# Half of a shared expert chunk moved in front of the expert tiles, other banks for the last values, another order of the output chunks

## The edit

In both ffn layers steps 0 and 1 of the shared expert's chunk 3 run in front of the expert tiles, and steps 2 and 3 stay behind them. In the preparation the values of chunk 3 go to the first two banks of chunk 2's half (`value_banks`), so they wait for the eviction of chunk 2's values and no longer for the last rest; they run between the dots of chunks 1 and 2, ScalarE evicts them ahead of the last two middle parts, and GpSimd copies the first two tiles' `nsd` ahead of chunk 3's last two low parts. At the end of attn_b TensorE multiplies output chunks 0 and 1 before it transposes chunk 3.

```diff
@@ -312,6 +312,10 @@
             first = 4 * ((c + 1) % 2)
             return range(first, first + 4)
 
+        def value_banks(c):
+
+            return chunk_banks(min(c, NC - 2))[0:2]
+
         block = ctx.enter_context(nc.Block())
 
 
@@ -665,12 +669,15 @@
                 for k in range(KI):
                     shared_step(2, k)
 
+                shared_out(2, KI - 1)
+                for k in range(2):
+                    shared_step(NC - 1, k)
+
                 pe.wait_ge(f_slots[f].sem, f_slots[f].item(0))
                 turn_in(0, 0)
-                shared_out(2, KI - 1)
                 step(0, 0, word, 0, 0)
 
-                pe.wait_ge(f_res[f].sem, f_res[f].item(2))
+                pe.wait_ge(f_hid[f].sem, f_hid[f].item((NC - 1) * KI + 1))
                 step(0, 1, word, 0, 1)
                 with pe.Fori(0, (SLOT_TILES - 2) // 4) as i:
                     word = load_word(pe, i * 4)
@@ -680,7 +687,9 @@
                 for s in range(2 + (SLOT_TILES - 2) // 4 * 4, SLOT_TILES + 1):
                     step(0, s, word, SLOT_TILES - 4, s)
 
-                shared(NC - 1)
+                for k in range(2, KI):
+                    shared_step(NC - 1, k)
+                shared_out(NC - 1, KI - 1)
 
             if last_phase >= 2:
                 ffn(0, 1)
@@ -703,9 +712,12 @@
 
                 def values(c):
 
-                    pe.wait_ge(b_rest.sem, b_rest.item(4 * c + 3))
+                    if c == NC - 1:
+                        pe.wait_ge(b_tokv.sem, b_tokv.item(2 * c - 1))
+                    else:
+                        pe.wait_ge(b_rest.sem, b_rest.item(4 * c + 3))
                     for n in range(4 * c, 4 * c + 4):
-                        for ahead, bank in zip(range(2), chunk_banks(c)):
+                        for ahead, bank in zip(range(2), value_banks(c)):
                             ins = nc.tensor.matmul(PS[:, bank, n % 4 * D:(n % 4 + 1) * D],
                                                    xT[:, n * P + ahead:(n + 1) * P + ahead], W[:, W_BV:W_BV + D],
                                                    start=True, stop=True)
@@ -727,10 +739,12 @@
                     values(c - 2)
                     project_chunk(c)
                 values(NC - 2)
-                for c in range(NC - 1):
-                    dots(c)
-                dots(NC - 1)
+                dots(0)
+                dots(1)
                 values(NC - 1)
+                dots(2)
+                dots(3)
+                pe.wait_ge(b_rest.sem, b_rest.item(4 * NC - 1))
                 pe.wait_ge(b_tokv.sem, b_tokv.item(2 * NC - 1))
                 pe.wait_ge(b_nsd.sem, b_nsd.item(0))
 
@@ -859,19 +873,28 @@
                     step(last, k, last * BODY + k)
 
 
-                for n in range(NT):
-                    if n % 4 == 0:
-                        pe.wait_ge(t_on.sem, t_on.item(n + 3))
-                    ins = nc.tensor.transpose(PS[:, n // 4, (n % 4) * P:(n % 4 + 1) * P], on[:, n], ident)
-                    if n % 4 == 3:
-                        ins.then_inc(b_on_turn.sem, 1)
-                for n in range(NT):
-                    if n % 4 == 0:
-                        pe.wait_ge(b_on_col.sem, b_on_col.item(n // 4))
-                    ins = nc.tensor.matmul(PS[:, 4 + n // 4, (n % 4) * P:(n % 4 + 1) * P], onT[:, n * P:(n + 1) * P],
-                                           W[:, W_BO:W_BO + D], start=True, stop=True)
-                    if n % 4 == 3:
-                        ins.then_inc(b_out.sem, 1)
+                def turn_chunk(c):
+
+                    pe.wait_ge(t_on.sem, t_on.item(4 * c + 3))
+                    for n in range(4 * c, 4 * c + 4):
+                        ins = nc.tensor.transpose(PS[:, c, (n % 4) * P:(n % 4 + 1) * P], on[:, n], ident)
+                    ins.then_inc(b_on_turn.sem, 1)
+
+                def output_chunk(c):
+
+                    pe.wait_ge(b_on_col.sem, b_on_col.item(c))
+                    for n in range(4 * c, 4 * c + 4):
+                        ins = nc.tensor.matmul(PS[:, 4 + c, (n % 4) * P:(n % 4 + 1) * P], onT[:, n * P:(n + 1) * P],
+                                               W[:, W_BO:W_BO + D], start=True, stop=True)
+                    ins.then_inc(b_out.sem, 1)
+
+                for c in range(NC - 1):
+                    turn_chunk(c)
+                output_chunk(0)
+                output_chunk(1)
+                turn_chunk(NC - 1)
+                for c in range(2, NC):
+                    output_chunk(c)
 
             if last_phase >= 3:
                 attention()
@@ -1126,8 +1149,10 @@
                     if s_min is None or s_min >= 1:
                         out_rows(s - 1)
 
+                add_shared(2)
+                for k in range(2):
+                    hidden_step(NC - 1, k)
                 columns(0, 0)
-                add_shared(2)
                 for s in range(2):
                     expert_step(0, s, s)
                 with dve.Fori(0, (SLOT_TILES - 2) // 4) as i:
@@ -1138,7 +1163,7 @@
 
                 def finish(c):
 
-                    for k in {0: (0, 1), 1: (2,), 2: (3,)}.get(c, ()):
+                    for k in {0: (2, 3)}.get(c, ()):
                         hidden_step(NC - 1, k)
                     if c == NC - 1:
                         add_shared(c)
@@ -1357,8 +1382,8 @@
 
                     nc.scalar.copy(wnow[:, k, 0:2 * INTER], w12[:, e, 0:2 * INTER]).then_inc(e_wgate[f].sem, 1)
 
-                def shared_gelu(c, word=None):
-                    for k in range(KI):
+                def shared_gelu(c, word=None, parts=range(KI)):
+                    for k in parts:
                         n = c * KI + k
                         act.wait_ge(f_gate[f].sem, f_gate[f].item(n))
                         act.wait_ge(f_hid[f].sem, f_hid[f].spare(n, 2))
@@ -1370,6 +1395,7 @@
                     shared_gelu(c)
                 act.wait_ge(f_experts[f].sem, f_experts[f].item(0))
                 shared_gelu(NC - 2, load_word(act, 0))
+                shared_gelu(NC - 1, parts=range(2))
 
                 def gelu(s, k):
                     act.wait_ge(e_gate[f].sem, e_gate[f].item(s))
@@ -1389,7 +1415,7 @@
                     gelu(s, s)
                     if s + 2 < SLOT_TILES:
                         place_weights(s + 2, (s + 2) % 4, expert_of(word, s + 2 - (SLOT_TILES - 4)))
-                shared_gelu(NC - 1)
+                shared_gelu(NC - 1, parts=range(2, KI))
 
             if last_phase >= 2:
                 ffn(0, 1)
@@ -1405,6 +1431,12 @@
                 def middle(c, t):
                     act.wait_ge(b_rest.sem, b_rest.item(4 * c + t))
                     nc.scalar.copy(part(c, t, 1), rests[:, c % 2, t]).then_inc(b_mid.sem, 1)
+
+                def evict_values(c):
+                    act.wait_ge(b_tok.sem, b_tok.item(c))
+                    for bank, dst in zip(value_banks(c), (vals, vnext)):
+                        nc.scalar.copy(dst[:, 4 * c:4 * c + 4].rearrange("p n d -> p (n d)"), PS[:, bank])\
+                            .then_inc(b_tokv.sem, 1)
 
                 for c in range(NC + 1):
                     if c < NC:
@@ -1417,13 +1449,13 @@
                         if c >= 2:
                             act.wait_ge(b_prods.sem, b_prods.item(c - 2))
                         nc.scalar.copy(keyf[:, c % 2, 0:CH], PS[:, key]).then_inc(b_keyf.sem, 1)
+                    if c == NC:
+                        evict_values(c - 1)
                     if c > 0:
                         middle(c - 1, LOW)
                         middle(c - 1, UP)
-                        act.wait_ge(b_tok.sem, b_tok.item(c - 1))
-                        for bank, dst in zip(chunk_banks(c - 1), (vals, vnext)):
-                            nc.scalar.copy(dst[:, 4 * c - 4:4 * c].rearrange("p n d -> p (n d)"), PS[:, bank])\
-                                .then_inc(b_tokv.sem, 1)
+                    if 0 < c < NC:
+                        evict_values(c - 1)
                     if c < NC:
                         act.wait_ge(b_turned.sem, b_turned.item(2 * c))
                         nc.scalar.copy(part(c, LOW, 0), PS[:, low_]).then_inc(b_hi.sem, 1)
@@ -1464,8 +1496,11 @@
                         par = ((k - HG) // HG) % 2
                         nc.scalar.activation(esm[:, par, 1], esm[:, par, 0], ACT.Exp).then_inc(t_exp.sem, 1)
 
-                for k in range(4):
-                    act_unit(0, k, k)
+                act_unit(0, 0, 0)
+                act_unit(0, 1, 1)
+                act.wait_ge(b_low.sem, b_low.item(4 * NC - 1))
+                act_unit(0, 2, 2)
+                act_unit(0, 3, 3)
                 with act.Fori(0, UNITS // BODY - 1) as i:
                     for k in range(4, BODY + 4):
                         act_unit(i, k)
@@ -1530,8 +1565,17 @@
                              keyf[:, :, CH:CH + 1]):
                     nc.gpsimd.memset(edge, 0.0).then_inc(b_edge.sem, 1)
 
```

(17 more changed lines are left out.)

## What the kernel has to compute

```python
def geglu(x, w1, w2, w3):
    return jax.nn.gelu(x @ w1, approximate=False) * (x @ w2) @ w3      # 128 -> 512 -> 128

x = x + attn_a(layernorm(x))          # a gated linear recurrence over time
x = x + ffn(layernorm(x))
x = x + attn_b(layernorm(x))
x = x + ffn(layernorm(x))             # the same weights

# ffn: a shared expert for all tokens, and one of 8 experts for each
shared = geglu(xf, w1s, w2s, w3s)
idx = jnp.argmax(xf @ Wg, axis=-1)
for e in range(8):
    y = geglu(xf, W1[e], W2[e], W3[e])
    final = final + jnp.where((idx == e)[:, None], y, 0.0)
return shared + final

# attn_b: 16 heads of 8, relative positions
scores = (Q @ K.T + u @ K + rel_shift(Q @ r.T + v @ r.T)) / sqrt(8)
out = softmax(scores) @ V
return out @ Wo + bo
```

## Where the time went without the edit

| | |
|---|---|
| median of 3 runs | 582.44 us (578.22 to 583.1) |
| profiled execution | 578.09 us, span 576.3 us |
| mean granted TensorE clock | 0.951 |
| PE busy | 502.0 us (87%) |
| DVE busy | 375.6 us (65%) |
| ACT busy | 345.1 us (60%) |
| POOL busy | 178.7 us (31%) |

### Profiler output for the unedited kernel

How to read it: one execution, slowest core, us unless ns; L and a number is a source line. 1 busy time by engine, 2 the same in 40 slices (tenths; PEclk the granted TensorE clock), 3 DMA queues, 4 the chain that set the end, 5 groups by cost and what they waited for, 6 DMA issues and landing times. The chain is left out here.

```text
span 576.3 us, 14177 instructions
## 1 busy us (share of the span) xinstructions
PE 502.0 (87%) x4474; PEld 374.0 (65%) x4475; DVE 375.6 (65%) x953; ACT 345.1 (60%) x721; POOL 178.7 (31%) x280
## 2 busy tenths in 40 slices
PE   2999747897999997676999999999996899799997
PEld 1422126454999984355777777777775456799994
DVE  4599967363344437794898998999984382344444
ACT  5411028522455535884899999999995723355531
POOL 0277730046133340265022222322221027033330
PEclk9999977799899999995899999999999799899999
DMA  8990000001311108266943234224000001311105
GB/s 288 361 178 0 0 2 1 1 29 47 53 41 41 38 10 180 87 209 224 320 138 96 74 113 134 62 77 137 2 2 2 1 18 52 49 44 43 41 11 146
DMA packets 79502, 48.27 MB, mean 84 GB/s; under 512 B 11284, under 2 KB 75722, under 8 KB 79460
## 3 DMA queue, kind: packets, MB, share of 16 engines
q1 hardware_dynamic: 76968, 43.58, 26.8%
q0 software_dynamic: 2496, 4.22, 2.3%
HBM read 32.11 MB, written 16.58 MB: 84 GB/s over the span
## 5 line engine op out<-in xcount | busy, mean ns | idle before, releaser
L1443 ACT ACTIVATE xT<-PS,nmax 128x256 f32<-128x256 f32 x256 | 103.2, 522 | 6.8 <-DVE nmax L1234 6.4
L1232 DVE TENSOR_REDUCE mxs<-PS 128x4 f32<-128x1024 f32 x64 | 78.4, 1224 | 2.2
L1518 POOL DMA_INDIRECT token_out<-arena,slot_ids x46 | 45.2, 983 | 101.9 <-DVE arena L1110 99.8
L1450 ACT COPY arena<-PS 128x512 f32<-128x512 f32 x128 | 72.8, 660 | 0.3 <-PE PS L806 0.2
L1377 ACT ACTIVATE arena<-PS 128x512 f32<-128x512 f32 x46 | 27.5, 597 | 74.2 <-PE PS L629 74.2
L806 PE MATMUL PS<-C,xT 128*128 128x128 f32 x512 | 69.3, 278 | 2.3 <-ACT arena L1450 1.4
L1117 DVE TENSOR_TENSOR arena<-arena,PS 128x512 f32<-128x512 f32 x46 | 31.6, 688 | 58.2 <-PE PS L636 53.2
L806 PEld LDWEIGHTS PS<-C,xT 128*128 128x128 f32 x512 | 57.2, 142 | 8.8 <-ACT arena L1450 3.6
L1512 POOL DMA_INDIRECT slot_rows<-xn,slotu x32 | 31.1, 971 | 82.7 <-DVE slotu L1065 73.6
L1229 DVE COPY_PREDICATED PS<-msk,PS 128x512 f32<-128x512 uint8 x64 | 44.4, 693 | 17.9 <-POOL nsd_now L1559 7.6
L1503 POOL TENSOR_TENSOR arena<-arena 128x512 f32<-128x512 f32 x32 | 40.4, 1267 | 38.1 <-DVE arena L954 34.4
(11 more groups left out here) (150 smaller groups left out, 887.5 us busy)
## 6 DMA issues: line engine op xcount, KB each, us to landing
arena<-query_parts SPq DMA_DIRECT2D x96, 128.0 KB
query_parts<-arena SPq DMA_DIRECT2D x12, 384.0 KB, 3.3
w<-w_dram SPq DMA_DIRECT2D x2, 2048.0 KB, 14.0
arena<-key_parts SPq DMA_DIRECT2D x24, 128.0 KB
slot_rows<-crow SPq DMA_DIRECT2D x2, 1483.5 KB, 11.6
arena<-slot_rows SPq DMA_DIRECT2D x46, 64.5 KB, 1.8
w3t<-w_dram SPq DMA_DIRECT2D x8, 256.0 KB, 6.3
arena<-token_out SPq DMA_DIRECT2D x8, 256.0 KB, 3.6
```

Of the source, the lines that this page charges most:

```text
L1232: nc.vector.tensor_reduce(mxs[:, k % 2], main, AX_X, ALU.max).then_inc(s_max.sem, 1)
L1443: nc.scalar.activation(pr[:, k % 2, a], main[:, a], ACT.Exp, scale=SCALE, bias=nmax[:, (k // HG) % 2, h:h + 1]).then_inc(s_exp.sem, 1)
L1450: nc.scalar.copy(prT[:, k % 2, 2 * a:2 * a + 2].rearrange("p a t -> p (a t)"), PS[:, 5 + a])\
L1518: pool.indirect_dma_start(token_out[:, :], bass.IndirectOffsetOnAxis(ap=slot_ids[:, s:s + 1], axis=0), er[:, s], None, bounds_check=TOK - ...
```

## Timing with the edit

Faster: a run takes 1.5% less time than it did.

The kernel after takes 571.32 us (median of 4 runs, 571.01 to 573.79), against 581.8 us (578.22 to 583.1) for the kernel before in the same comparison. The ratio of the runs is 0.985, 95% interval [0.9816, 0.9884]: 1.5% or 8.7 us faster; the medians lie 10.5 us apart. The forecast was 572.5 us, with 567 to 578 as its range.

What follows compares the result with a forecast made beforehand. Four stretches were taken to bound the end in turn, each with another limit; 5.2 us (both expert layers) + 3.5 (preparation) + 1.7 (output) = 10.4 of 582.4 us, so about 572; predicted 572.5 us, between 567 and 578.

Steps and rivals of the forecast that it cites:

- four stretches: Stretches said to bound the end in turn, each with another limit: expert layers 5.2 us, preparation 3.5 us, output 1.7 us.
- The moved steps fill TensorE's idle stretch: Ahead of the expert tiles: moved shared work fills the 4.21 us gap; first tile no later, up to 0.7 us earlier.
- The steps moved are as long as the gap: Ahead of the expert tiles: the two moved shared steps, 4.32 us, with chunk 2's product ahead of them fill the gap.
- At the end of the kernel 2.6 us come back: Second layer's tail: only five VectorE additions remain behind the returning rows' DMA, ending at 571.0 instead of 573.58 us.
- At the end of the first ffn layer two VectorE multiplications leave the chain: First layer's tail, VectorE's chain behind the DMA: two multiplications of about 0.69 us leave it, 1.4 us.
- The last values start sooner in other banks: Preparation: values begin near 259.5 instead of 262.43 us, first pick near 266: 3.5 us, or 2 at the lower clock.
- The slower side: Attention's 64 units: engines fall into step worse, 0.2 us each, 13 us against 10, ending at 585 us; slower with 0.04.
- Output chunks 0 and 1 ahead of chunk 3: Output stage: last bias about 2 us earlier and these chunks first, against VectorE's 3.07 us of idling: 1.7 us.

## Review

### Why the prediction was right, and which of its terms were mis-sized

The forecast, 572.5 us with a gain of 10.4 us from four stretches, came out: 571.32 us, ratio 0.985 [0.9816, 0.9884]. The main cause of the gain, by time, is the move of two steps of the shared expert's fourth chunk in front of the expert tiles: with that part alone the kernel took 575.93 us against 580.26 (ratio 0.9918, 4.8 us, by the interval 2.9 to 6.7). Over the traces that is, on average, 0.95 us in the tiles of each of the two layers, and in the trace of that kernel 2.1 us at the end and 0.8 us at the end of the first ffn layer. The new banks and order of the preparation alone gave 2.8 us (ratio 0.9952, by the interval 1.5 to 4.1, so that the order of the two parts is not certain), and the other order of the output chunks 1.7 us by the trace; it was not run alone. Together that is 9.3 us, near the measured 8.7. That the sum came so near is in part luck, as its misses have both signs: the preparation gave 1.0 to 1.4 us more than its term, the end of the kernel 0.5 to 0.8 us less, and of the 1.4 us at the first layer's end nothing was left in the trace of the kernel after.

- *The moved steps fill TensorE's idle stretch of 4.2 us ahead of the expert tiles, and the first tile starts up to 0.7 us earlier, as TensorE no longer restarts slowly.* The mechanism was right, its size too small; the idle stretch was 4.21 us in the first layer and 3.91 in the second. From chunk 2's last product but one to the last product of the last tile, eight layers of four kernels with an empty gap took 71.96 to 73.62 us (mean 72.7); six layers with the moved steps took 71.67 to 71.82 (mean 71.8): 0.95 us a layer on average, and 0.1 to 1.95 from trace to trace. It is won inside the first tiles and hardly at their start: the first tile's gate products began 7.13 to 7.56 us into this stretch without the moved steps and 7.21 to 7.25 us with them. The reason is the clock: in the 7.8 us in which the first tiles run the granted clock was 0.64 to 0.83 in the eight layers and 1.00 in the six. Of the eight, those at 0.78 to 0.83 took 71.96 to 72.64 us and those at 0.64 and 0.65 took 73.27 to 73.62, and a tile's gate products took up to 1.92 us (the 1.2 GHz level) instead of 1.06 (the 2.4 GHz level). It was shown apart from the moved work: four useless products in each gap of the kernel before, with nothing moved, gave a ratio of 0.9927 [0.9897, 0.9957], and clock 1.00 in the first tiles. So filling the gap was worth nearly as much as the move (4.2 against 4.8 us, with intervals that overlap). The Trainium skill, "TensorE: Matmul & The Clock Gate", section "Why this matters for your kernels", advises against idle gaps between bursts of matmuls, as the gate falls back to half rate; the 1.92 against 1.06 us agree. The Trainium skill, the same page, section "What's actually happening", says that the number of slow matmuls at the start of one kernel differs from run to run; the 71.96 to 73.62 us of the same work show a spread of this kind behind a gap in the middle.
- *The steps moved are as long as the gap.* Nearly, and a little too long. With useless products in the gap TensorE took up the first tile's transpose 5.36 and 5.00 us into the stretch, as soon as the rows were there; with the moved steps it was at 6.32 us, still busy with them. This fits the stretch of 71.8 us with the steps and of 71.06 and 70.59 us with the useless products, which ended before the rows came.
- *At the end of the kernel 2.6 us come back, as five VectorE additions stay behind the DMA.* It was 1.8 to 2.1: from the first to the last addition 5.37 us before, 3.29 to 3.55 with the moved steps. The rows of a chunk land one load after another, and in the kernel after VectorE waits 0.20 and 0.52 us for later chunks, which the forecast took to be there.
- *At the end of the first ffn layer two VectorE multiplications leave the chain, 1.4 us.* From the first to the last of the additions there it was 1.2 us (8.22 us before, 6.99 after), and from the last tile's last product to the last addition 15.40 to 15.70 us in five kernels without the moved steps and 14.40 to 14.73 in three with them. The preparation behind it took this back in the kernel after: from that addition to chunk 2's values it was 28.74 us instead of 27.98. What the forecast left out there is the clock: the projection of chunk 2 took 4.29 us at a granted clock of 0.65, not 2.81 at 1.00, and VectorE waited 1.05 us for it. The 6 us for which TensorE now idles ahead of the preparation do not decide this. With the moved steps alone it idles as long (6.01 us), and the projection took 2.81 us; with six useless products in that idle stretch it took 4.37 us; and in the kernel before with useless products ahead of its tiles, where TensorE idles 2.16 us, it took 4.72 us. What decides where the slow stretch falls stays open. The mean clock does not tell its price: from the last tile to chunk 2's values it was 0.88 both in a trace that took 42.14 us and in one that took 43.23 us, against 0.96 and 43.38 us before.
- *The last values start sooner in other banks, the first pick (VectorE's first masking of scores) comes 3.5 us earlier.* It came 4.5 to 4.9 us sooner (14.25 us behind chunk 2's values before, 9.35 and 9.77 with the new order), as the values ran at full clock (2.03 us, not 3.79), and the dots' result came 0.56 us later, not 1.5. Both moves were needed: the banks without GpSimd's earlier copies left 14.27 us, the copies without the banks 12.85, and of the latter's 1.4 us some 0.85 go with a higher clock in that trace (0.76 against 0.50 from the last values to the first pick), as in the kernel before the scores ended only 0.55 us ahead of the pick. Of the 4.5 us the time alone shows 2.8; in the trace of that kernel the units took 168.14 us instead of 166.34, and the second layer's tiles 73.27 instead of 71.98.
- *The slower side: the 64 units of attn_b fall into step worse, by 0.2 us each.* It did not come. The units took 166.3 us before and 167.3 after, and 167.2 and 167.3 in two kernels whose preparation was left as it was, so not even that 0.9 us can be put down to the earlier start. What moves the units between 166.2 and 168.1 us stays open.
- *Output chunks 0 and 1 ahead of chunk 3: 1.7 us.* The stage fell from 4.53 to 2.82 us, 1.71 us; every kernel with the old order had 4.53 or 4.54.

One reading of mine fell on the way. From the one pair of profiles, before and after, the moved steps seemed worth 2.5 us; timed alone they gave 4.8. The pair had met a mild restart in both layers before (72.45 and 71.98 us) and a slow projection in the preparation after, and the starts lay 1.7 us apart for no reason in the change.

### What to carry to other kernels

An idle gap of TensorE costs its own length and then the slow restart (here 0.95 us on average and up to 1.95 us behind gaps of about 4 us), so price work moved into it by what follows the gap too, and look at several traces of the same code, as the restart differs from one to the next. Where the granted clock is low, look for the instruction that ran slow on the chain and not at the mean of the stage. Before a wait is taken away, look for the wait that ends just behind it: here the scores and GpSimd's copy gave 0.0 and at most 1.4 us each and 4.5 to 4.9 us together. Work taken off a tail is won only down to the next limit, here rows that land chunk by chunk.

### What the runs showed of the hardware that was not expected

Work of no use made the kernel faster: four products that feed nothing, in a gap of about 4 us in each of two layers, gave 4.2 us by the ratio of 0.9927 (577.57 against 580.72 us by the medians, 3.2 us). At another place six such products, 5.32 us long, did not keep the clock up in the sparse stretch behind them: it was 0.88, against 0.84 and 0.88 in two kernels without them. In such a stretch the place of the low clock counted and not its mean: the same projection took 2.81 us at a granted clock of 1.00 and 4.29 to 4.72 us at 0.59 to 0.65, and VectorE waited 1.05 to 1.89 us for the slow ones.
